# A change of expert behind the last step, fetched two steps sooner into unused memory

**Profiler page.** How to read it: one execution, slowest core, us unless ns; L and a number is a source line. 1 busy time by engine, 2 the same in 40 slices (tenths; PEclk the granted TensorE clock), 3 DMA queues, 4 the chain that set the end, 5 groups by cost and what they waited for, 6 DMA issues and landing times.

```text
span 1637.8 us, 21951 instructions
## 1 busy us (share of the span) xinstructions
PE 1553.7 (95%) x8501; PEld 1033.9 (63%) x8502; DVE 812.1 (50%) x1539; ACT 335.5 (20%) x493; POOL 250.5 (15%) x234
## 2 busy tenths in 40 slices
PE   6999999999899999999989999899999999999995
PEld 4566666557779999999887555444444444444442
DVE  7545447998877889994897333111111111111111
ACT  2321112001223245560372210100100000001000
POOL 1087820000000000000000027111111111111110
PEclk9999999999999999999989999999999999999998
DMA  9900010000004625313111327925629211613315
GB/s 273 334 2 1 2 61 1 1 1 1 1 1 116 159 82 172 67 33 84 32 47 59 145 54 154 332 66 195 221 54 322 91 48 53 211 44 122 135 30 193
DMA packets 85337, 163.79 MB, mean 100 GB/s; under 512 B 18874, under 2 KB 48816, under 8 KB 85001
## 3 DMA queue, kind: packets, MB, share of 16 engines
q1 hardware_dynamic: 66903, 119.07, 22.4%
q0 software_dynamic: 12096, 23.27, 6.2%
q10 hardware_dynamic: 6258, 20.40, 4.4%
HBM read 127.75 MB, written 37.56 MB: 101 GB/s over the span
## 4 chain that ended last, share of the span: by engine, by line
PE 65%; DVE 11%; POOL 8%; issue 6%; DMA 4%; SPq 3%; ACT 1%; DVEq 1%; POOLq 0%
PE bank L803 30%; PE bank L1629 7%; POOL slot_table L1312 7%; PE bank L1667 5%; PE bank L1531 5%; PE bank L1588 3%; PE bank L713 2%; DVE arena L2388 2%; DVE arena L2357 2%; SPq L372 2%; PE bank L1467 2%; PE bank L1414 2%; DMA expert_in<-arena 2%; PE bank L1715 1%; POOL expert_in L671 1%
## 5 line engine op out<-in xcount | busy, mean ns | idle before, releaser
L803 PE MATMUL bank<-arena 128*64 128x384 f32 x3312 | 539.7, 487 | 3.6 <-DMA arena<-in_L_ffn_w_down_dram 2.4
L803 PEld LDWEIGHTS bank<-arena 128*64 128x64 f32 x3312 | 236.7, 137 | 295.0 <-issue 290.2
L1156 DVE SCALAR_TENSOR_TENSOR arena<-bank,arena 64x384 f32<-64x384 f32 x88 | 50.3, 610 | 352.6 <-DMA arena<-out_dram,arena 198.3
L1667 PE MATMUL bank<-arena 125*125 125x198 f32 (+1 forms) x1200 | 192.4, 322 | 9.7 <-DVE arena L2357 9.6
L1667 PEld LDWEIGHTS bank<-arena 125*125 125x125 f32 x1200 | 186.2, 196 | 13.8 <-DVE arena L2357 13.7
L1629 PE MATMUL bank<-arena 128*125 128x192 f32 x960 | 163.2, 328 | 0.0
L1629 PEld LDWEIGHTS bank<-arena 128*125 128x125 f32 x960 | 157.7, 189 | 0.1
L1312 POOL DMA_INDIRECT slot_table<-arena x80 | 109.9, 1374 | 104.6 <-issue 104.6
L2194 DVE TENSOR_TENSOR arena<-arena,bank 125x417 f32 x186 | 109.5, 589 | 27.2 <-PE bank L1467 18.9
L664 POOL MEMSET arena<- 1x2500 f32 x1 | 2.2, 2177 | 599.0 <-DVE arena L2340 599.0
L2388 DVE SCALAR_TENSOR_TENSOR arena<-arena 125x1250 f32<-125x1250 f32 x60 | 91.1, 1519 | 4.4 <-ACT arena L1904 4.3
(11 more groups left out here) (307 smaller groups left out, 1570.7 us busy)
## 6 DMA issues: line engine op xcount, KB each, us to landing
arena<-in_L_ffn_w_gate_dram SPq DMA_DIRECT2D x9, 2304.0 KB, 9.0
arena<-in_L_ffn_w_up_dram SPq DMA_DIRECT2D x9, 2304.0 KB, 10.3
arena<-in_L_ffn_w_down_dram SPq DMA_DIRECT2D x9, 2304.0 KB
arena<-score_rows ACTq DMA_DIRECT2D x18, 585.9 KB
expert_in<-arena SPq DMA_DIRECT2D x23, 384.0 KB, 10.0
arena<-expert_in ACTq DMA_DIRECT2D x23, 384.0 KB, 3.3
arena<-in_L_mix_w_qkv_dram SPq DMA_DIRECT2D x2, 2304.0 KB, 17.4
xn_columns<-arena SPq DMA_DIRECT2D x1, 3750.0 KB, 14.9
```

The source lines that it names most:

```text
L803: ins = tp.matmul(ps[bank][HP * h:HP * h + HP, 0:384], frm[:, b, k, HP * h:HP * h + HP], ew[h][i][:, k, n * 384:(n + 1) * 384], start=(k = ...
L1667: ins = tp.matmul(ps[bank][0:T, c * width:(c + 1) * width], ptile[0:T, j % NPT, dt * T:(dt + 1) * T], values(n - first, st), start=(st == ...
```

**Starting point.**

| what | value |
|---|---|
| median of 3 runs | 1640.06 us (1639.51 to 1644.37) |
| the profiled execution's own time | 1639.86 us |
| its span | 1637.8 us |
| busy: PE, DVE, ACT, POOL | 95%, 50%, 20%, 15% of the span |
| granted TensorE clock, mean | 0.985 |
| weight loads in section 6 of the page | w_gate, w_up, w_down: 9 each, 2304 KB each |

**Task.**

```python
def _L0_ffn_ref(x, router_w, w_gate, w_up, w_down, ws_gate, ws_up, ws_down, sg_w, sg_b):
    ...
    probs = jax.nn.softmax(x @ router_w, axis=-1)
    gates, idx = jax.lax.top_k(probs, TOPK_ROUTED)
    gates = gates / jnp.sum(gates, axis=-1, keepdims=True)
    ...
    g = jax.nn.silu(jnp.einsum('bsd,edh->bseh', x, w_gate))
    u = jnp.einsum('bsd,edh->bseh', x, w_up)
    expert_out = jnp.einsum('bseh,ehd->bsed', g * u, w_down)
    routed = jnp.einsum('bse,bsed->bsd', dense_g, expert_out)
    shared = jax.nn.silu(x @ ws_gate) * (x @ ws_up) @ ws_down
    alpha = jax.nn.sigmoid(x @ sg_w + sg_b)
    return alpha * shared + (1.0 - alpha) * routed
```

**Modification.** Before the step of each change is put in the list, 2 is taken off where it is `NTM` or more; its place in the order stays last. Instead of the number of the half, the list holds the address for each of the three matrices, and such a change has the address `SPARE`, memory in which the rows of the shared expert's part lay. For this SyncE waits for the stores of these rows before the first change, and the down load waits for the gate load of the same change, with which it shares its place.

```diff
+        SPARE = [SMALL + 2 * EWW, SMALL + 3 * EWW, SMALL + 2 * EWW]
+        assert 4 * EWW <= V12 + NT * D
...
-        change_i = route(3 * NB1, I32).rearrange("p (v r) -> p v r", v=3)
+        chu = route(NB1)
+        change_i = route(5 * NB1, I32).rearrange("p (v r) -> p v r", v=5)
...
             sp.wait_ge(s_et, 2)
+            sp.wait_ge(s_fout, 32 * NT)
             for c in range(NB1):
                 at_step = sp.value_load(change_i[0:1, 0, c:c + 1], min_val=0, max_val=NTM)
                 e = sp.value_load(change_i[0:1, 1, c:c + 1], min_val=0, max_val=NE - 1)
-                b = sp.value_load(change_i[0:1, 2, c:c + 1], min_val=0, max_val=1)
+                to = [sp.value_load(change_i[0:1, 2 + i, c:c + 1], min_val=0, max_val=ARENA - EWW) for i in range(3)]
                 for i, (w, done, each) in enumerate(((w_gate, s_g, 2), (w_up, s_up, 2), (w_down, s_y, 1))):
                     sp.wait_ge(s_ew[i], 16 * (c + 2))
+                    if i == 2:
+                        sp.wait_ge(s_ew[0], 16 * (c + 3))
                     sp.wait_ge(done, at_step * each + 1)
-                    sp.dma_start(arena[:, bass.ds(b * (EW[i][1] - EW[i][0]) + EW[i][0], EWW)].rearrange("p (k n) -> p k n", k=KD),
+                    sp.dma_start(arena[:, bass.ds(to[i], EWW)].rearrange("p (k n) -> p k n", k=KD),
                                  w[bass.ds(e, 1)].rearrange("e (k p) n -> p (e k) n", p=P)).then_inc(s_ew[i], 16)
             for i in range(3):
                 sp.wait_ge(s_ew[i], 16 * (NB1 + 2))
-            sp.wait_ge(s_fout, 32 * NT)
             sp.wait_ge(s_accout, 16 * (2 * NTM - 1))
...
+                step(dv.tensor_scalar(chu[0:1], cht[0:1], float(NTM), None, ALU.is_ge))
...
-                for v, what in enumerate((cht, che, isr)):
+                step(stt(out=cht[0:1], in0=chu[0:1], scalar=-2.0, in1=cht[0:1], op0=ALU.mult, op1=ALU.add))
+                for v in range(5):
+                    what = (cht, che)[v] if v < 2 else chc
+                    if v >= 2:
+                        to = EW[v - 2]
+                        step(dv.tensor_scalar(chc[0:1], isr[0:1], float(to[1] - to[0]), float(to[0]), ALU.mult, ALU.add))
+                        step.wait()
+                        step(stt(out=chc[0:1], in0=chu[0:1], scalar=float(SPARE[v - 2] - to[0]), in1=chc[0:1],
+                                 op0=ALU.mult, op1=ALU.add))
                     step.wait()
...
-                    if v < 2:
+                    if v < 4:
                         step(ins)
                 ins.then_inc(s_et, 1)
```

**Forecast.** TensorE was taken to set the pace where the change acts, with the last store setting the end. 1640.06 us less 1.7 us gave 1638.3 us, 8 times in 10 between 1636.3 and 1640.6 us.

**After the run.** Run time stayed within half a per cent, down by 0.32%.

| | before | changed |
|---|---|---|
| median of 12 runs | 1640.48 us (1635.39 to 1647.23) | 1636.64 us (1629.77 to 1638.32) |
| ratio, 95% interval | | 0.9968 [0.9952, 0.9983] |
| span of the profiled execution | 1637.8 us | 1634.2 us |
| last expert product's end to the end of the span | 19.1 us | 16.4 us |
| issue of the last store to the end of the span | 15.4 us | 12.3 us |

The kernel became faster, by about 0.3% with an interval from 0.17 to 0.48%. That is more than the 1.7 us (0.1%) that was forecast. The median lies just inside the range of the forecast (1636.3 to 1640.6 us), but a gain of over 0.3% had been given a chance of 0.05; the interval covers both sides of 0.3%. The ratio is not the quotient of the two medians, which is 0.9977.

The account below looks back on a forecast made before the run.

Parts of the forecast that it names:

- 8.8 us of waiting is not the price: At the end, SyncE's down load and the last store ended together at about 1628.3 us; removing the load gains less than 8.8 us.
- the 9.5 us from the last landing to the end of the span: After the last store, the 9.5 us to the end of the span were to stay unchanged.
- the size of that cost, 1.7 us: At the last store: up to 2.3 us for contention, but with twice the rows only 1.7 us taken back.
- a toll from the steps holds at the end: Store waits of 5.17 us beside a load and 2.83 us without were applied to the last store: up to 2.3 us.
- the new place costs nothing: Two steps earlier, the moved loads lie beside row stores that TensorE did not wait for, so no cost was counted.
- The extra vector operations: Few operations on seven numbers, long before the end, beside products that do not wait for them; no cost was counted.

**Why the prediction was too small.**

**The main cause.** The last store of output rows no longer stands behind the 2304 KB load of a down matrix that nothing uses. With the load beside it the store took 5.9 us from issue to landing, without it 2.9 us. The stretch from the store's issue to the end of the span fell from 15.4 us to 12.3 us. Moving the loads alone in the kernel before, with none of the other new code, gave 1638.16 us against 1642.38 us, ratio 0.9977 [0.9966, 0.9987]. With the down load alone put back behind the last product in the changed kernel, the store took 5.2 us again and the ratio to the kernel before was 0.9986 [0.9976, 0.9997]; with gate and up put back and the down load left early the store took 2.9 us and the ratio was 0.9975 [0.9965, 0.9986].

**Right: 8.8 us of waiting is not the price.** SyncE waited 8.8 us for the down load and then only 0.2 us for the store. The prediction said that both ended together, so that only what the load cost the store could be won. The gain in the trace is 3.1 us and not 8.8 us; the 9.5 us from the last landing to the end of the span stayed.

**Wrong: the size of that cost, 1.7 us.** It was taken from two stores in the steps, which kept GpSimd waiting 5.17 us with a load beside them and 2.83 us without, a difference of up to 2.3 us; 0.6 us was then taken off because the last store has twice the rows. It measured 5.9 - 2.9 = 3.0 us. Both parts of this step failed:

- The two stores are not alike. Each has 64 slots, but empty slots move nothing. In the kernel before, the DMA queues (packets, MB, share; q0 carries GpSimd's gathers and stores, q1 SyncE's loads) show 0.03 MB for the store behind the 5.17 us (1525.7 to 1526.5 us) and 0.20 MB for the one behind the 2.83 us (1546 to 1550 us). A store of 0.02 MB (1455 to 1458 us) with no load beside it kept GpSimd waiting 2.21 us:

```profile
q0 software_dynamic: 48, 0.03, 11.5%
...
q0 software_dynamic: 48, 0.20, 22.6%
...
q0 software_dynamic: 48, 0.02, 3.1%
...
1458.45 0.95 POOL L690 DMA_INDIRECT arena<-out_dram,arena  x1 [2.21 <-DMA out_dram<-arena]
```

  Like against like, the toll is 5.17 - 2.21 = 3.0 us, the size that the last store lost. The 5.17 us is also the shortest of the 13 waits for row stores beside a load in that kernel (up to 6.62 us). These waits hold the start of GpSimd's next operation as well, but with and without a load alike, so that it drops out of their difference.
- The last store has 128 slots, but fewer rows to write than a full store of 64. The DMA queues of the changed kernel from 1622 to 1626 us show all of it:

```profile
q0 software_dynamic: 80, 0.12, 7.8%
...
out_dram<-arena POOLq DMA_INDIRECT x1, 2.9
```

  It moved 0.12 MB, less than the 0.20 MB of a store of 64 full slots; at 3 KB a row (768 numbers of 4 bytes) that is an estimated 38 rows, and the other slots were empty. The 64-slot stores of the kernel before landed in 2.9 us in the median as well. So there was nothing to take off for more rows.

**Right in kind: a toll from the steps holds at the end, as long as the load lasts.** In the kernel before, a row store beside a load had its first packet 4.1 to 4.2 us after its issue in all 13 cases in the steps, and 1.5 us after it in the 31 cases without a load. The load did not have to end first. The store behind the 5.17 us, with its descriptors out at 1522.48 us, had no packet until 1525.7 us (first line), then moved all of its 48 beside the load (next two lines, 1525.7 to 1526.5 us), and the load went on alone (last line, 1526.5 to 1527.8 us):

```profile
q1 hardware_dynamic: 430, 1.32, 102.8%
...
q1 hardware_dynamic: 93, 0.29, 91.0%
q0 software_dynamic: 48, 0.03, 11.5%
...
q1 hardware_dynamic: 144, 0.39, 79.1%
```

The last store of the kernel before had its first packet 4.0 us after its issue, against 1.6 us in the changed kernel. Where the load had less left, the toll was smaller: with all three loads or the down load alone put back, the load's packets ended 4.1 and 4.0 us after the store's issue, and not 5.0 us, and the store landed in 5.0 and 5.2 us. With half the down load put there, which was over before the store's first packet, the store lost nothing (2.9 us). The prediction took a toll of 2.3 us over to the end; the way of reckoning held, and its size did not.

**Right: the new place costs nothing.** The row stores beside the moved loads waited longer, 6.25 us for the longest, but TensorE's idle time before its 3312 expert products was 3.2 us, against 3.6 us. The extra vector operations did not hold TensorE either: they ran from 985 to 998 us, and between 975 and 1100 us TensorE waited for loads and for ScalarE, but in neither kernel for VectorE.

**What stays open.** The trace accounts for some 3.0 us: 19.1 - 16.4 = 2.7 us behind the last product and 0.3 us beyond the span. The timed ratio of 0.9968 is 5.2 us (2.8 to 7.9 us), and the difference of the medians 3.84 us; 3.0 us lies inside that interval. Single runs of one kernel spread over several us (1635.39 to 1647.23 us before). The two fastest runs of the changed kernel (1629.77 and 1632.66 us) had a granted clock of 0.992 and 0.991, the other ten 0.985 to 0.988; so part of the timed gain may be the clock of those runs. With all three loads put back, and with the down load alone put back, the changed kernel was still 0.09% and 0.14% faster than before, of which 0.04 to 0.05% is seen, in the stretch behind the last product (18.5 and 18.8 us against 19.1 us) and beyond the span. Whether the new code gives the rest, some 0.05 to 0.1%, was not settled.

**What to carry to other kernels.**

Look for transfers that are still under way when the last store is issued, even useless ones, and do not price them by the wait that is put down to them. Where two waits end together, the gain is what the later one would take with the other gone. The trace often holds both halves of that price, a transfer beside a load and one without, but only if they move the same number of bytes: count the bytes in the queues, not the rows in the code. What the load has left at that moment is the upper bound of the price. A bulk load may run beside small stores in the middle of a kernel at no cost, so long as the engine that sets the pace has slack there.

**What the runs showed of the hardware.**

- A small store issued while a big load was under way did not share with it at first, and did later. In the kernel before, a row store without a load had its first packet 1.5 us after its issue, and one with a load beside it 4.1 to 4.2 us after, some 2.6 us later, and then the two moved together. Of the last store, with its descriptors out at 1623.45 us, no packet moved between 1625 and 1626 us, when all 131 were the load's; 55 of its 80 came between 1626.5 and 1627 us. The Trainium skill, in "DMA: Bandwidth & Descriptors", section "Queues, rings and completion order", says that each DMA engine goes round the queues with work, a whole packet at a time. The trace agrees in so far as the row stores in the steps were served while the load went on; but the first turn took some 2.6 us, in which the load moved 1.1 MB (353 packets of the profile from 1523.1 to 1525.7 us), and what makes it that long no record here shows.
- With gate and up put back and the down load left early, the store before the last gather, with the gate load beside it, held GpSimd for 5.77 us instead of 2.86 us and cost the end nothing.
- Five kernels with the changed code had 1.72 to 1.74 us of device time beyond the span, the kernel before and the one with the loads moved alone 2.05 and 2.06 us. In those five VectorE's copy after the last product began some 0.35 us later, and one packet of the queue of instructions (q14) moved between 1617 and 1624 us; in the other two none did. Whether these three marks have one cause was not tried.
